# Five attention stages on eight cores: the keys' spread in four parts, other requests reordered, and new priorities of the scheduler

**Trace summary.** How to read it: one execution, slowest core, us unless ns; L and a number is a source line. 1 busy time by engine, 2 the same in 40 slices (tenths; PEclk the granted TensorE clock), 3 DMA queues, 4 the chain that set the end, 5 groups by cost and what they waited for, 6 DMA issues and landing times.

```text
span 645.6 us, 16221 instructions; the slowest of 8 cores (636.9 to 645.6 us)
## 1 busy us (share of the span) xinstructions
PE 564.9 (88%) x6382; PEld 263.5 (41%) x6382; DVE 503.4 (78%) x1032; ACT 466.1 (72%) x642; POOL 147.1 (23%) x310
## 2 busy tenths in 40 slices
PE   6876859999988998988998998999998998889982
PEld 4533423333544444344444433454353634333421
DVE  6964788998778795796779789968986797999804
ACT  5766436889765988756776876778886787778990
POOL 4622400274213400001010450102701331000000
PEclk9988967999997999898899988999998999999997
DMA  4678699000791500076001047502359010000000
GB/s 106 160 145 101 137 162 249 4 3 2 183 128 48 155 3 1 1 102 105 1 2 53 3 153 102 63 2 103 137 90 135 9 52 2 2 2 2 2 10 9
DMA packets 16963, 44.06 MB, mean 68 GB/s; under 512 B 946, under 2 KB 6068, under 8 KB 16758
## 3 DMA queue, kind: packets, MB, share of 16 engines
q1 hardware_dynamic: 16856, 43.00, 33.4%
q0 software_dynamic: 32, 0.02, 0.0%
HBM read 27.67 MB, written 15.04 MB: 66 GB/s over the span
## 4 chain that ended last, share of the span: by engine, by line
PE 58%; DVE 27%; issue 8%; ACT 7%; POOL 0%; DVEq 0%; POOLq 0%; ACTq 0%
PE out_bank L1321 19%; DVE part_max L1693 18%; PE work L1393 11%; PE work L1302 8%; ACT probs L1526 6%; PE work L1348 3%; PE work L1368 3%; PE work L1373 2%; DVE neg_max L1700 2%; PE work L1439 1%; PE work L1466 1%; PE work L1432 1%; PE work L1473 1%; PE work L1333 1%; PE work L1480 1%
## 5 line engine op out<-in xcount | busy, mean ns | idle before, releaser
L1693 DVE TENSOR_REDUCE part_max<-work 128x1 f32<-128x512 f32 x576 | 360.3, 684 | 55.2 <-PE work L1393 53.7
L1526 ACT ACTIVATE probs<-work 128x1024 f32<-128x1024 f32 (+2 forms) x344 | 333.0, 1019 | 79.8 <-PE work L1302 74.1
L1321 PE MATMUL out_bank<-probs,vx 128*9 128x256 f32 (+2 forms) x2752 | 189.1, 390 | 1.3 <-ACT probs L1526 1.2
L1393 PE MATMUL work<-kx,qx 51*128 51x512 bf16 (+5 forms) x928 | 159.0, 331 | 7.9 <-DVE part_max L1693 3.4
L1302 PE MATMUL work<-qx,kx 51*128 51x256 bf16 (+3 forms) x1312 | 121.3, 278 | 28.8 <-ACT probs L1526 8.9
L1393 PEld LDWEIGHTS work<-kx,qx 51*128 51x128 bf16 (+1 forms) x928 | 46.6, 95 | 111.5 <-issue 58.0
L1321 PEld LDWEIGHTS out_bank<-probs,vx 128*9 128x9 f32 (+1 forms) x2752 | 59.1, 91 | 78.9 <-issue 40.9
L1302 PEld LDWEIGHTS work<-qx,kx 51*128 51x128 bf16 (+3 forms) x1312 | 53.5, 97 | 87.4 <-issue 26.2
L1911 POOL CAST max_part<-neg_max 128x8 bf16<-128x8 f32 x40 | 9.7, 242 | 275.1 <-DVE neg_max L1707 225.2
L1542 ACT CAST qx<-work 3x512 bf16<-3x512 f32 x80 | 45.8, 573 | 15.5 <-PE work L1432 14.4
L1952 POOL TENSOR_TENSOR rstd<-var_eps,half_neg 128x2 f32<-128x2 f32 x16 | 11.7, 731 | 126.4 <-DVE var_eps L1779 126.4
(11 more groups left out here) (150 smaller groups left out, 503.5 us busy)
## 6 DMA issues: line engine op xcount, KB each, us to landing
kx<-k_parts SPq DMA_DIRECT2D x12, 1200.8 KB
k_parts<-k_part SPq DMA_DIRECT2D x6, 1200.8 KB, 7.8
ctx_n<-in_ctxT_dram SPq DMA_DIRECT2D x6, 800.5 KB, 9.7
k_parts<-k_part SPq DMA_DIRECT2D x6, 800.5 KB, 7.9
k_parts<-k_part SPq DMA_DIRECT2D x6, 400.2 KB, 8.2
w_rest<-in_w_rest_dram SPq DMA_DIRECT2D x2, 930.0 KB, 24.0
phi<-in_mask_dram SPq DMA_DIRECT2D x2, 800.5 KB, 5.6
ctx_n<-in_ctx_dram SPq DMA_DIRECT2D x2, 768.0 KB
```

The lines of the kernel that those rows point to most:

```text
L1321: last = nc.tensor.matmul(out_bank[HEAD_SUMS * h4:HEAD_SUMS * h4 + VW, seen], vx[k, j.b][0:m, tl, 4 * quad + h4, :], probs[0:m, slot, a, p ...
L1393: return nc.tensor.matmul(o_, qx[j.b][half, pair, 128 * i:128 * i + 128], kx[k, j.b][half, pair, at:at + n], start=start, stop=stop, tile_ ...
L1526: nc.scalar.activation(prob, score, ACT.Exp).then_inc(probs_ready.sem, 1)
L1693: nc.vector.tensor_reduce(part_max[:, slot - 2, h4, i, c:c + 1], s[:], AX_X, ALU.max).then_inc(free, 1)
```

**Timings so far.**

- time, median of 3 runs: 648.71 us (646.22 to 652.28)
- the profiled execution: its time, and its span: 647.42 us, 645.6 us
- spans of the eight cores: 636.9 to 645.6 us
- granted TensorE clock of the slowest core, mean: 0.943
- busy: TensorE, VectorE, ScalarE, GpSimd: 564.9, 503.4, 466.1, 147.1 us
- chain that ended last: PE 58%, DVE 27%, issue 8%, ACT 7%
- transfers: 44.06 MB, mean 68 GB/s

**Computes.**

```python
def _mha(q_in, kv_in, wq, bq, wk, bk, wv, bv, wo, bo):
    ...
    scores = jnp.einsum('bhqd,bhkd->bhqk', Q, K) / math.sqrt(dk)
    probs = jax.nn.softmax(scores, axis=-1)
    attn = jnp.einsum('bhqk,bhkd->bhqd', probs, V)
    attn = attn.transpose(0, 2, 1, 3).reshape(B, Sq, D)
    return attn @ wo + bo
sa = _mha(tgt, tgt, sa_wq, sa_bq, sa_wk, sa_bk, sa_wv, sa_bv, sa_wo, sa_bo)
x = _layernorm(tgt + sa, ln1_g, ln1_b)
ca = _mha(x, src, ca_wq, ca_bq, ca_wk, ca_bk, ca_wv, ca_bv, ca_wo, ca_bo)
x = _layernorm(x + ca, ln2_g, ln2_b)
ff = jax.nn.relu(x @ ff_w1 + ff_b1) @ ff_w2 + ff_b2
x = _layernorm(x + ff, ln3_g, ln3_b)
...
# the third and fourth stage: causal attention, attention to the context, feed-forward
w = jax.nn.softmax(logits.astype(jnp.float32), axis=-1).astype(q.dtype)
...
# the fifth stage
scores = scores * m - (1.0 - m) * jnp.asarray(10000000000.0, scores.dtype)
attn = jax.nn.softmax(scores, axis=-1)
...
# the last
KV = jnp.einsum('bnd,bne->bde', K_phi, value)
Z = 1.0 / (jnp.einsum('bnd,bd->bn', Q_phi, K_phi.sum(axis=1)) + ATTN_EPS)
attn = jnp.einsum('bnd,bde->bne', Q_phi, KV) * Z[..., None]
```

**Modification.** The spread of a context job's keys becomes four tasks, one for each quad (two pairs), each with two transfers, a semaphore of its own for each batch and quad, and a wait on the scores of the same quad of the job before, where one spread of all pairs waited for the last quad's. The maxima of a quad wait for its part. The mask's rows get their own semaphore. `load_soon` (first output weights, rows of biases, both residuals) is ordered behind the second input and no longer behind `clear`; the second context is requested once the last part of the first spread has begun. The scheduler gets ranks by quad, and new values for its ranks and weights, so that the orders of all engines change.

```diff
--- before.py
+++ after.py
@@ -185,7 +185,7 @@
     if name == "load_rest":
         return [("sp", 1.5, 1.5), ("bus", 14.0, 14.0), ("dma", 0, DMA_LATENCY)]
     if name == "load_soon":
-        return [("sp", 2.5, 2.5), ("bus", 3.0, 3.0), ("dma", 0, DMA_LATENCY)]
+        return [("sp", 2.5, 2.5), ("bus", 5.0, 5.0), ("dma", 0, DMA_LATENCY)]
     if name == "load_mask":
         return [("sp", DMA_ISSUE, DMA_ISSUE), ("dma", 0, DMA_LATENCY)]
     if name == "load_ctxn":
@@ -213,7 +213,7 @@
         n = (5.0, 3.2, 1.8)[t[2]]
         return [("sp", 0.6, 0.6), ("bus", n, n), ("dma", 0, DMA_LATENCY)]
     if name == "kspread":
-        return [("sp", 1.0, 1.0), ("bus", 15.0, 15.0), ("dma", 0, DMA_LATENCY)]
+        return [("sp", 1.0, 1.0), ("bus", 4.3, 4.3), ("dma", 0, DMA_LATENCY)]
     if name == "qr":
         return [("pe", 0.655, 0.82), ("act", 1.18, 1.28)]
     if name == "kr":
@@ -284,28 +284,28 @@
 
 
 
-NEARLY = 0.12
+NEARLY = 0.08
 
 
 
 U_MX = 1.0
 
-U_ST = 5.0
-
-U_PV = 5.5
+U_ST = 6.0
+
+U_PV = 6.5
 
 URGENCY = {"mt": 1,  "nm": 0.5, "qc": 1.5, "mx": U_MX, "mxt": U_MX - 0.5, "st": U_ST,
            "pv": U_PV, "kv": 1.5, "phik1": 1.5, "phik2": 5, "phik3": 5, "kproj": 5, "vproj": 4}
 
-SELF_LEAD = 3.0
-
-CLOSING = 6.2
-
-LATER = 2.0
-
-LATER1 = 2.5
-
-KEYS_FIRST = -7.5
+SELF_LEAD = 1
+
+CLOSING = -28
+
+LATER = 0
+
+LATER1 = 1
+
+KEYS_FIRST = -6
 
 BANK_APART = 0.25
 
@@ -317,47 +317,63 @@
 
 BATCH_LEAD = 0.0
 
-MX_BACK = -2.5
-
-HELD_RANK = -9.0
+MX_BACK = 1
+
+HELD_RANK = -27.7
 
 EXP_SELF = True
 
 
-FIRST_LEAD = 9.5
+FIRST_LEAD = 10
 
 
 
 RANK_OF = {
-    ('f0', 1, 0): -7.5, ('f0', 1, 1): -4,
-    ('f1', 1, 0): -1, ('f1', 1, 1): -6.5, ('f1', 3, 0): 3.0, ('f1', 3, 1): 2,
-    ('ff', 1, 0): -1.5, ('ff', 1, 1): -8, ('ff', 3, 1): 1.0,
-    ('kproj', 1, 0): -2.5, ('kproj', 1, 1): 2.5, ('kproj', 4, 0): 0.5,
...
-    ('vproj', 3, 0): 1, ('vproj', 4, 0): 3.0, ('vproj', 4, 1): -8.0,
+    ('ff', 1, 1): 18.5,
+    ('kproj', 2, 0): -11, ('kproj', 4, 0): 17.5,
+    ('ksplit', 0, 0): -22,
+    ('kv', 4, 0): 6.5,
+    ('lnA', 1, 0): -6.5,
+    ('load_ctxn', 4, 0): 17,
+    ('mxt', 1, 0): 4.5, ('mxt', 3, 1): -48, ('mxt', 4, 0): -13,
+    ('mxt', 1, 0, 1): 3,
+    ('mx', 0, 0, 3): 43, ('mx', 0, 1, 3): -0.5, ('mx', 1, 0, 0): 22.5, ('mx', 1, 1, 1): 18.5, ('mx', 1, 1, 2): 19, ('mx', 1, 1, 3): -2.5,
...
+    ('tat', 3, 1): 4,
+    ('tsu0', 3, 1): 13.5,
+    ('vproj', 1, 0): -8, ('vproj', 3, 1): -9, ('vproj', 4, 0): 14.5,
 }
+
+
+BY_QUAD = ("mx", "mxt", "nm", "mt", "st", "pv", "qc")
+
+
+def quad_of(t):
+
+    return t[2] // 2 if t[0] in ("mx", "st") else t[2]
 
 
 @lru_cache(None)
 def urgency(t):
     name, j = t[0], t[1]
     own = RANK_OF.get((name, j.p, j.b), 0)
+    if name in BY_QUAD:
+        own += RANK_OF.get((name, j.p, j.b, quad_of(t)), 0)
     if j == Job(0, 0):
         return URGENCY.get(name, 0) - FIRST_LEAD + own
     later = (LATER if j == Job(0, 1) else 0) + (LATER1 if j == Job(1, 1) else 0)
@@ -501,7 +517,8 @@
             if label in ("part1", "part2") and kind(j) == CROSS:
                 stored.append(add("kstore", j, int(label[4]), after=parts))
         if kind(j) == CROSS:
-            add("kspread", j, after=stored + ([last_scores(old)] if old else []))
+            for quad in range(NQUAD):
+                add("kspread", j, quad, after=stored + ([last_scores(old, quad)] if old else []) + ([("kspread", j, quad - 1)] if quad else []))
         else:
             made = parts + ([last_scores(old)] if old else [])
             for z in range(NQUAD // 2):
@@ -510,8 +527,8 @@
         for c in range(len(VCHUNK[kind(j)])):
             last = [add("vproj", j, c, after=last)]
 
-    def last_scores(j):
-        return ("st",) + score_steps(j, NQUAD - 1)[-1]
+    def last_scores(j, quad=NQUAD - 1):
+        return ("st",) + score_steps(j, quad)[-1]
 
     def last_values(j):
         return ("vproj", j, len(VCHUNK[kind(j)]) - 1)
@@ -531,7 +548,7 @@
             prepare_keys(j, [x])
         else:
             prev = crosses[crosses.index(j) - 1] if j != crosses[0] else None
-            add("load_ctx", j, after=[last_values(prev)] if prev else [])
+            add("load_ctx", j, after=[last_values(prev)] + ([("begun", ("kspread", prev, NQUAD - 1))] if prev == FIRST_CROSS else []) if prev else [])
             prepare_keys(j, [("load_ctx", j)])
         last = ("qc", j, NQUAD - 1)
         if j.p in BIASED_OP:
@@ -546,7 +563,7 @@
             last = add("load_ctxn", j, after=[("kv", Job(j.p, j.b - 1))] if j.b else [last_values(crosses[-1]), mask_applied])
             for name in ("phik1", "phik2", "phik3", "kv"):
                 last = add(name, j, after=[last])
-    add("load_soon", Job(0, 0), after=[("clear", Job(FIRST_CROSS.p, B - 1))])
+    add("load_soon", Job(0, 0), after=[("load_x", Job(0, 1))])
     for b in range(B):
         waiting[("bop", Job(0, b))].append(("load_soon", Job(0, 0)))
     add("turn", Job(1, 0), after=[("load_soon", Job(0, 0))])
@@ -555,12 +572,12 @@
         if t[0] == "qproj" and t[1].p or t[0] == "kproj" and t[1].p == 2:
             waiting[t].append(("turn", Job(min(t[1].p, 2), 0)))
 
-    add("load_rest", Job(1, B - 1), after=[("kspread", Job(1, B - 1))])
+    add("load_rest", Job(1, B - 1), after=[("kspread", Job(1, B - 1), NQUAD - 1)])
     for t in waiting:
         if t[0] in ("bop", "op", "qproj", "kproj") and (t[1].p > 1 or t[0] in ("bop", "op") and t[1].p == 1):
             waiting[t].append(("load_rest", Job(1, B - 1)))
 
-    add("amask", Job(MASKED, 0), after=[("kspread", Job(1, B - 1)), ("load_mask", Job(0, B - 1))])
+    add("amask", Job(MASKED, 0), after=[("kspread", Job(1, B - 1), NQUAD - 1), ("load_mask", Job(0, B - 1))])
     add("load_mask", Job(0, B - 1), after=[("load_rest", Job(1, B - 1)), ("tsu1", Job(0, B - 1))])
     for t in waiting:
         if t[0] in ("load_ctx",) and masked(t[1]) and t[1].b == 0 or t == ("kproj", Job(3, 0), 0):
@@ -595,7 +612,7 @@
     def rows_made(j, quad):
 
         z = quad // 2
-        return [("qr", j, z)] + ([("kspread", j), ("clear", Job(FIRST_CROSS.p, j.b))] if kind(j) == CROSS else [("kr", j, z)])
+        return [("qr", j, z)] + ([("kspread", j, quad), ("clear", Job(FIRST_CROSS.p, j.b))] if kind(j) == CROSS else [("kr", j, z)])
 
     def more_maxima(k):
 
@@ -977,8 +994,9 @@
         k_rows = Signal(sem("k_rows"), [(a[1], 2 * a[2] + u) for a in tasks("kr", on="dve") for u in range(2)])
         bias_added = Signal(sem("bias_added"), [a[:2] for a in tasks("bop", "bff", on="pool")])
         k_stored = Signal(sem("k_stored"), key_jobs[CROSS], 16 * 3)
-        k_spread = [Signal(sem(f"k_spread{b}"), [(j, n) for j in key_jobs[CROSS] if j.b == b for n in range(4 if masked(j) else 2)], 16)
-                    for b in range(B)]
+        k_spread = {(b, quad): Signal(sem(f"k_spread{b}{quad}"), [j for j in key_jobs[CROSS] if j.b == b], 2 * 16)
+                    for b in range(B) for quad in range(NQUAD)}
+        mask_spread = [sem(f"mask_spread{b}") for b in range(B)]
         quads = [a[1:] for a in tasks("nm", on="pool")]
         max_ready = Signal(sem("max_ready"), [a[1:] for a in tasks("nm", on="dve")])
         max_split = Signal(sem("max_split"), [q + (n,) for q in quads for n in range(4)])
@@ -1068,9 +1086,9 @@
 
             return prev_in(post_jobs, j)
 
-        def wait_last_use(eng, j):
-
-            eng.wait_ge(scores_ready.sem, scores_ready.at(score_steps(j, NQUAD - 1)[-1]))
+        def wait_last_use(eng, j, quad=NQUAD - 1):
+
+            eng.wait_ge(scores_ready.sem, scores_ready.at(score_steps(j, quad)[-1]))
 
         def wait_quad_maxima(eng, j, quad):
 
@@ -1216,18 +1234,21 @@
                     wait_key_part(sp, j, task[2])
                     store_part(sp, kp_d[k, j.b], k_part[k], task[2], K_BLOCKS, KEYS[k], k_stored)
                 elif name == "kspread":
+                    quad = task[2]
+                    pairs = slice(2 * quad, 2 * quad + 2)
                     if same_kind_before(j) is not None:
-                        wait_last_use(sp, same_kind_before(j))
+                        wait_last_use(sp, same_kind_before(j), quad)
                         apart(sp)
-                    wait_apart(sp, k_stored.sem, k_stored.at(j))
+                    if quad == 0:
+                        wait_apart(sp, k_stored.sem, k_stored.at(j))
                     for a in range(2):
-                        sp.dma_start(kx[k, j.b][HALF * a + MAX_ROWS:HALF * a + MASK_ROW, :, :], by_head(kp_d[k, j.b], a))\
-                            .then_inc(k_spread[j.b].sem, 16)
-                    if masked(j):
+                        sp.dma_start(kx[k, j.b][HALF * a + MAX_ROWS:HALF * a + MASK_ROW, pairs, :], by_head(kp_d[k, j.b], a)[:, pairs, :])\
+                            .then_inc(k_spread[j.b, quad].sem, 16)
+                    if masked(j) and quad == 0:
                         wait_apart(sp, amask_stored, 16)
                         for a in range(2):
```

(37 more changed lines are left out.)

**After the run.** Run time went down by 3.8%.

The changed kernel takes 624.81 us (median, 624.16 to 626.26), the kernel before 648.7 us beside it (median of three, 646.22 to 652.28): a ratio of 0.962, 95% interval 0.959 to 0.965. That is 3.8% less, some 24 us, where 640 us were forecast.

A forecast was written before the change was run, and what follows sets the result against it. TensorE (busy 88% of the span) and VectorE (78%) were taken to bound the kernel. Gains of 3 + 2 + 1 + 2 + 1 = 9 us from 648.7 us gave about 640 us, range 627 to 653.

The forecast's parts named there:

- The split spread wins nothing by itself: Second attention's first maxima, at 68.8 us: they start just after their query rows, not on the keys; no gain.
- The 4.54 us of TensorE at 55.7 us with no releaser: TensorE's wait inside the scores during crowded transfers; half of it counted as gain, 2 us.
- Later spreads, quad by quad: Stretches at 250, 350 and 450 us: parts may start while the layer before's last scores run; 2 us.
- The residuals, 3 us: At the start: requesting residuals right behind the second input removes GpSimd's wait and TensorE's idleness behind it; 3 us.
- The clock, 1 us: From 60 to 90 us, granted clock 0.73: denser work may raise it; 1 us.
- The new orders, 1 us: Over the kernel: the reordering of work adds perhaps 1 us.
- The way to a slower kernel: Steady part: priorities fit estimated durations, in-order engines wait on one another, 10 us more idle, 656 us; slower by over 1% 0.14.

**Why the prediction was wrong: right in direction, too small by a factor of nearly three.**

The main cause is the size of the keys' transfers. A keys' spread requested whole is two transfers of 1.2 MB. While it moves, no load of TensorE's own code is seen for so long that TensorE runs dry; in four parts the code comes 3 to 5 us earlier and TensorE works on. With the changed kernel's orders and requests kept and the spread whole again, the median core took 635.7 us (632.4 to 641.0 over four runs, by the four cores whose clock was not lowered); with the split 619.9 us, and 620.3 us with all four parts requested together as late as the whole spread. The order of the matmuls is the same in all three. So the split gives some 16 of the 21 us that the median core gained. TensorE's code loads, 7 to 14 us apart where little is transferred, are 15 to 25 us apart beside the gaps in the kernels with a whole spread; once it stood 3.92 us in the midst of one product, after 4 of its 16 matmuls, and in sum 7 to 14 us on each core of the kernel before. With parts these gaps are gone on nearly every core. What the code loads wait for, and whether they are held in the transfer engines or asked for late, was not seen; that they cause the gaps is read from their standing side by side, in two different orders of work.

- **"The split spread wins nothing by itself", as the first maxima start on their query rows and not on the keys.** This is the step that failed. That no maxima waited for keys was right. But the split alone, in the orders of before, took the kernel from 646.9 to 636.1 us, 11 us (9 us on the median core). What a transfer does to those who do not wait for its data was left out.
- **The 4.54 us of TensorE at 55.7 us with no releaser: half of it, 2 us, as a gain of moving the second context.** The gap was rightly tied to crowded transfers, but it was read as one of its kind and put down to the wrong request. Two more stood in the same trace, 1.84 us at 299.7 and 1.92 us at 493.6 us, each behind a whole spread. The split alone brought the first to 0.98 us and removed the others.
- **Later spreads, quad by quad, 2 us for earlier starts.** Wrong in mechanism. With all four parts requested together, as late as the whole spread was, the kernel took 625.1 us, the same as with the parts apart. The size of a transfer gave the gain and not its start. Nor did maxima gain by waiting for their own part: with the spread whole TensorE stood 0.4 us at most for keys.
- **The residuals, 3 us.** The wait went as forecast, GpSimd's 7.75 us wholly and TensorE's from 3.23 to 0.99 us. It did not reach the end in full. With both requests put back the median core of the changed kernel was 2 us slower (621.8 and 619.9 us); in the orders of before the second context, moved behind the spread, cost 6.25 us of wait, and the split with both early requests took 639.5 us where the split alone took 636.1.
- **The clock, 1 us.** Far under-sized. Time at the lower level fell from 62.9 to 42.9 us on the median core, worth up to 9 us (half of the 18.4 us less that TensorE was busy there). It was looked for from 60 to 90 us, where it stayed (0.73 and 0.74), and came later: from 90 to 600 us the time at the lower level is 32.6 us before and 8.6 after. The split alone left it at 32.5 us there, the new orders alone at 16.2, so the denser orders give most of it. In the changed kernel with the spread whole again it was 21.6 us; there 6.8 us at the lower level began in the gap of 3.92 us.
- **The new orders, 1 us.** Under-sized. With the spread whole and the old requests they took the median core from 641.1 to 636.0 us, 5 us; beside the split, still with the old requests, from 631.7 to 621.8 us, 10 us. TensorE's gaps of 0.2 to 1 us, 36.7 us a core before, fell to 31.8 us with the new orders alone and stayed at 35.8 us with the split alone. Split and orders by themselves give 9 and 5 us and together 19, so they may help each other; the difference of 5 us is no larger than the scatter of one kernel's dies (633.0 to 638.2 us with the orders alone). Which of the new priorities matter was not tried.
- **The way to a slower kernel,** engines that wait on one another in new orders for 10 us, did not occur. Its own time, 656 us, lay above the top of the stated range, 653; the measured 624.8 us lies below its foot, 627.

The Trainium skill, page "DMA: Bandwidth & Descriptors", section "Queues, rings and completion order", says that a DMA engine takes turns between its queues packet by packet, a packet being typically some 9 to 17 descriptors. By that rule a code load, once asked for, would not have to wait for a spread's end. The traces do not bear it out: in the kernel with the spread whole again, 701 pieces of 3 KB of the kernel's own queue, some 44 on each of the 16 engines if evenly spread, went by in 16 us and none of the code queue, though TensorE ran dry. The measurement decides, with one thing open: whether the load was held in the engines or asked for late.

**What to carry to other kernels.**

Read "issue" gaps of TensorE as a class: when a group of matmuls that no wait divides is cut in two, look in the view of transfers whether its code queue is silent meanwhile (queue 8 here), and what large transfer fills the engines. Try a large, strided transfer in several requests, even when nobody waits for its data and they go out together. And measure new orders of work together with the transfers that disturb them: here the split alone gave 9 us on the median core, the orders alone 5, and both with the early requests 21.

**What the hardware showed that was not expected.**

- The same keys moved faster in parts. In the last stage the spread with the mask's rows is 2.61 MB in either kernel; whole it moved from 471.3 to 494.1 us at 116 GB/s, in four parts together from 462.0 to 478.7 us at 158 GB/s, 6 us less. Why is open, and so is whether the code comes earlier because the spread is over earlier.
- A code load of 16 KB, itself 1 to 2 us long, came some 10 us late beside a transfer that TensorE was not waiting for. The gap beside it was 0.8 to 6.4 us, and in one of 3.92 us 6.8 us at half the clock began.
